# Self-attention over an image on one core: two of the eight exponential tiles of each half image are added on GpSimd

## The chip, the cores and the metric

One core of one Trainium2 chip. The metric is device microseconds of one execution. The profile below comes from one profiled execution of the kernel before; all its times are from the start of that execution's span unless a duration is meant.

## The reference

The input is 4 images of 256 channels by 32 x 32 places (1024 places each), all in float32. Cut to what matters:

```python
xg = group_norm(x, 32 groups)                     # over the 256 channels
qkv = einsum('oc,bcn->bon', w_qkv, xg[:, :128])   # 4 heads of 32 channels
attn = softmax(einsum('bhdn,bhdm->bhnm', q, k) * 32 ** -0.5, axis=-1)
o = einsum('bhnm,bhdm->bhdn', attn, v).reshape(B, 128, 1024)
o = einsum('oc,bcn->bon', w_proj, o)
o = batch_norm(o) * gamma + beta                  # over images and places
out = x + concatenate([o, xg[:, 128:]])
```

## The kernel before, in words

**Halves and steps.** For each image b the 1024 queries are cut into two halves n of 512 (a bank of PSUM holds 512 float32 per partition). A half has 8 steps m, one for each 128 keys, so an image has 16 steps g = 8n + m and the kernel 64 steps s. A half is also counted as f = 2b + n, from 0 to 7. In step s TensorE makes the scores of all 4 heads, 128 keys by 512 queries each (`scores`, L626), ScalarE takes their exponentials into slot s mod 8 of the ring `probs` (L439, one tile of 128 x 4 x 512, so 128x2048), and TensorE multiplies them with v into the one bank `ps_o` (`weigh`, L642).

**The denominators.** No maximum is subtracted. For the sums over the keys, VectorE adds the eight exponential tiles of a half into `acc` (`add`, L882): seven additions at m = 1 to 7, the first of them straight from two slots. In the last half only six tiles go this way (`ADDED_LAST`), so five additions; the last two tiles are added up by TensorE. TensorE then sums `acc` over the partitions with a product by ones (`sum_up`, L653, after the wait of L651; in the last half `last_part`, L660). The sums go on: ScalarE copies them out (`take_sums`, L419), a DMA brings them into columns (`turn_sums`, L303), VectorE takes the reciprocals (`invert`, L888), two DMAs through HBM spread them over the partitions (L309, L315), and VectorE multiplies the attention's output by them (`finish`, L896). TensorE projects the result (`project`, L596), ScalarE copies it, and VectorE takes its statistics (L901).

**What sets the order.** The order on each engine is written out by hand. TensorE in step s makes the scores of s + 1, weighs s - 1, and then does the one thing that `extra` (L241 to L258) puts on this step: a quarter of q or k (L561) or half of v (L586) of the next image, the projection of a finished half (at the first step of the next half), the sums of a finished half (at the second step, so behind the scores of step 2 and ahead of those of step 3), or the group means (`group_means`, L547 and L548). Seven banks go round in this order, and each use waits for whatever frees the bank seven uses before: exponentials, a copy, or for the means `g_mean` (L821) and `g_var` (L829) of VectorE. The step that is first to need q and k of the next image needs `xn`, which VectorE normalises (L844) at step 5 of image 0 for image 1, and at the start of image b for image b + 1.

VectorE goes through the steps (L919 to L956): at the last step of a half it does `finish` for the half before, ahead of its addition; after the addition of certain steps come statistics of y, `invert`, group statistics and variances (image 0 steps 3 to 5, image 1 step 14, image 2 steps 0 and 1), `channel_stats` of the skipped channels (L790, image 0, the last four steps) and the rows of the skipped channels (L856, image 2, steps 10 to 13).

GpSimd makes the constants, then takes the reciprocal roots of the variances of three groups of tiles (`reciprocal_roots`, L360, each waiting for its `g_var`), and at the end the checks of the sums' range (L367 to L373) and the root for the batch norm (L378). ScalarE, before it writes slot s mod 8 again, waits until TensorE has weighed the tile of s - 8 and VectorE has added it (L428 to L437).

Of the kernel before, what the change touches and what calls it, by code (L numbers as in the profile page):

```python
# [7 lines left out]
ALU = mybir.AluOpType  # L8
# [3 lines left out]
P = 128  # L12
HEADS = 4
# [3 lines left out]
BANK = 512  # L17
# [9 lines left out]
RING = 8  # L27
BANKS = 7
ADDED = 8
# [3 lines left out]
def conv_attention(nc: bass.Bass, x, w_qkv, w_proj, gamma, beta, out):  # L33
# [5 lines left out]
    NH = N // BANK  # L39
    MC = N // P  # L40
    STEPS = NH * MC
    ADDS = ADDED - 1
    SC = HEADS * BANK // P
    SCALE = float(D) ** -0.5

# [3 lines left out]
    with ExitStack() as ctx:  # L49
        def sb(name, shape, dt=F32):  # L50
            return ctx.enter_context(nc.sbuf_tensor(name, shape, dt))
# [29 lines left out]
        skip_part = sb("skip_part", [P, B])  # L81
        probs = sb("probs", [P, RING, HEADS, BANK])
        acc = sb("acc", [P, NH, HEADS, BANK])
        sums = sb("sums", [P, BANK])
        sums_c = sb("sums_c", [P, NH, SC])
        sums_all = sb("sums_all", [P, B * NH, SC])
# [49 lines left out]
        pv_done = sem("pv_done")  # L136
        o_taken = sem("o_taken")
        add_done = sem("add_done")
        sums_done = sem("sums_done")
        sums_taken = sem("sums_taken")  # L140
        last_sums = sem("last_sums")
# [51 lines left out]
        def adds_before(b, n):  # L193

            return (b * NH + n) * ADDS

        def qk_steps(b):

# [137 lines left out]
        @block.gpsimd  # L336
        def _(pool):
            nc.gpsimd.memset(half[:], -0.5).then_inc(const_made, 1)
            nc.gpsimd.memset(ones[:], 1.0).then_inc(const_made, 1)
            nc.gpsimd.memset(ident[:], 0.0).then_inc(const_made, 1)  # L340
            nc.gpsimd.memset(group_avg[:], 1.0 / GC).then_inc(const_made, 1)
            pool.wait_ge(const_made, 4)
            nc.gpsimd.affine_select(out=ident[:], in_=ident[:], compare_op=ALU.not_equal, fill=1.0, base=0,
                                    pattern=[[-1, P]], channel_multiplier=1).then_inc(const_made, 1)
            by_group = group_avg[:].rearrange("p (g c) -> p g c", c=GC)

            nc.gpsimd.affine_select(out=by_group, in_=by_group, compare_op=ALU.is_ge, fill=0.0, base=0,
                                    pattern=[[-GC, P // GC], [0, GC]], channel_multiplier=1).then_inc(const_made, 1)
            pool.wait_ge(const_made, 6)
            nc.gpsimd.affine_select(out=by_group, in_=by_group, compare_op=ALU.is_ge, fill=0.0, base=GC - 1,  # L350
                                    pattern=[[GC, P // GC], [0, GC]], channel_multiplier=-1).then_inc(const_made, 1)

            pool.wait_ge(const_made, 7)
            nc.gpsimd.tensor_tensor(centre[:], ident[:], group_avg[:], ALU.subtract).then_inc(const_made, 1)

            def reciprocal_roots(i):

                cols = NORMED[i]
                pool.wait_ge(var_ready, i + 1)
                nc.gpsimd.tensor_tensor(r0[:, cols], g_var[:, cols], half[:, cols], ALU.pow).then_inc(pow_done, 1)  # L360

            for i in range(3):
                reciprocal_roots(i)

            pool.wait_ge(rec_done, last_f)
            pool.wait_ge(sums_in, B * NH * DMA)
            nc.gpsimd.tensor_copy(sums_all[:, last_f], sums_c[:, last_f % NH]).then_inc(range_parts, 1)  # L367
            pool.wait_ge(range_parts, 1)
            flat = sums_all[:].rearrange("p f e -> p (f e)")
            nc.gpsimd.tensor_scalar(in_range[:, 0], flat, LEAST, None, ALU.is_ge).then_inc(range_parts, 1)  # L370
            nc.gpsimd.tensor_scalar(in_range[:, 1], flat, MOST, None, ALU.is_le).then_inc(range_parts, 1)
            pool.wait_ge(range_parts, 3)
            nc.gpsimd.tensor_tensor(in_range[:, 2], in_range[:, 0], in_range[:, 1], ALU.mult).then_inc(range_known, 1)  # L373

            def bn_root(times):

                pool.wait_ge(bn_var, times)
                nc.gpsimd.tensor_tensor(bn[:, 1:2], bn[:, 0:1], half[:, 0:1], ALU.pow).then_inc(bn_pow, 1)  # L378

            bn_root(1)  # L380
            with pool.If(needs_maxima(pool)):
                bn_root(2)

        @block.scalar
        def _(act):
# [40 lines left out]
            def exponentials(s):  # L426

                wait(act, scores_done, s + 1)  # L428
                if s >= RING:

                    wait(act, pv_done, s - (RING - 1))
                    image, step = divmod(s - RING, STEPS)
                    n, m = divmod(step, MC)
                    if m < added(image, n):
                        wait(act, add_done, adds_before(image, n) + max(m, 1))
                    else:
                        wait(act, sums_done, image * NH + n + 1)  # L437
                for h, at in groups[s]:
                    nc.scalar.activation(probs[:, s % RING, h:h + len(at)], banks[:, at[0]:at[-1] + 1], ACT.Exp,  # L439
                                         scale=SCALE).then_inc(exp_done, 1)  # L440
# [79 lines left out]
        def _(pe):  # L520
# [125 lines left out]
            def sum_up(b, n):  # L646

                dst = home("sums", b, n)
                bank_free("sums", b, n)

                wait(pe, add_done, adds_before(b, n) + (added(b, n) - 1))  # L651
                for h in range(HEADS):
                    made = nc.tensor.matmul(dst[h * D:(h + 1) * D], ones[:], acc[:, n, h], start=True, stop=True)  # L653
                made.then_inc(sums_done, 1)
# [48 lines left out]
            for s in steps:  # L703
                wait(pe, exp_done, exps[s + 1])
                for i in range(PIECES):
                    made = last_part(probs[:, s % RING], LAST_COLS[i], LAST_SUMS[i], s == steps[0], s == steps[-1])
                    if s == steps[-1]:
                        made.then_inc(last_sums, 1)
                if s == steps[0]:
                    wait(pe, add_done, adds_before(B - 1, NH - 1) + (ADDED_LAST - 1))  # L710
                    for i in range(PIECES):
                        last_part(acc[:, NH - 1], LAST_COLS[i], LAST_SUMS[i], False, False)
            for s in range(B * STEPS - 3, B * STEPS):
# [59 lines left out]
        def _(dve):  # L773
# [96 lines left out]
            def add(b, g):  # L870

                n, m = divmod(g, MC)
                f = b * NH + n
                if 1 <= m < added(b, n):
                    s = b * STEPS + g
                    if m > 1:
                        wait(dve, add_done, adds_before(b, n) + (m - 1))
                    else:
                        wait(dve, sums_done, f - 1)
                    wait(dve, exp_done, exps[s + 1])  # L880
                    old = probs[:, (s - 1) % RING] if m == 1 else acc[:, n]
                    nc.vector.tensor_tensor(acc[:, n], old, probs[:, s % RING], ALU.add).then_inc(add_done, 1)  # L882

            def invert(f):

# [164 lines left out]
```

## Time and profile before

| | us |
|---|---|
| median of 3 runs | 199.26 |
| lowest and highest run | 198.41 to 201.24 |
| the profiled execution | 198.43 |
| span of its profile | 196.7 |
| busy in the span: TensorE | 177.4 (90%) |
| VectorE | 167.0 (85%) |
| ScalarE | 155.3 (79%) |
| GpSimd | 8.9 (5%) |

The span is the stretch that the profile covers; the 1.7 us between it and the execution's time lie around it. A share of busy time is an average over the start, the 64 steps and the end. A line of a timeline is one instruction or a run of like ones (x3): start, duration, engine, source line, operation, what it writes and reads, and in brackets how long the engine was idle before and what ended the wait.

### The profile page before, as it was taken

Reading aid. Unit: us, or ns where it says so; the run is one execution under the profiler, and the core shown is the slowest. Engines: PE = TensorE matmul, PEld = TensorE weight load, DVE = VectorE, ACT = ScalarE, POOL = GpSimd, SP = SyncE. Lnnn points to the kernel's source line nnn. Section 1 sums busy time; section 2 is a strip of 40 time slices with the busy share of each in tenths; the row PEclk is TensorE's granted clock in tenths of the full one; section 3 lists DMA queues with packets and bytes.
Section 4 is the critical chain, followed back from the end, with each engine's and each line's share of the span. In section 5 each row is a group of like instructions: output and inputs, shape, how many; then the busy total and the mean of one; then the engine's idle time right before and its main releaser. Section 6 shows DMA issues by size and latency. Waiting matters only on the chain.

```text
span 196.7 us, 5087 instructions
## 1 busy us (share of the span) xinstructions
PE 177.4 (90%) x2168; PEld 51.4 (26%) x2168; DVE 167.0 (85%) x170; ACT 155.3 (79%) x207; POOL 8.9 (5%) x20
## 2 busy tenths in 40 slices
PE   4999999999999999999599999999999989999400
PEld 4934322223322221242122221242121112123100
DVE  1369999879999999597959989599998979996774
ACT  2149789989899898988579898989998997893383
POOL 4100050000000000000020000000000000000400
PEclk9999999999999999999999999999999999999965
DMA  5990000000100010000100010000300012015038
GB/s 160 354 392 4 3 0 3 0 5 9 53 0 5 0 36 22 3 2 13 45 0 4 1 51 7 3 3 21 144 3 2 7 53 110 2 35 210 28 120 311
DMA packets 6867, 10.95 MB, mean 56 GB/s; under 512 B 2748, under 2 KB 3260, under 8 KB 6844
## 3 DMA queue, kind: packets, MB, share of 16 engines
q1 hardware_dynamic: 6268, 10.28, 14.2%
q8 instruction: 18, 0.29, 0.6%
q10 hardware_dynamic: 576, 0.33, 0.6%
q14 instruction: 5, 0.04, 0.1%
HBM read 6.29 MB, written 4.25 MB: 54 GB/s over the span
## 4 chain that ended last, share of the span: by engine, by line
PE 71%; DVE 11%; DMA 8%; issue 3%; ACT 3%; POOL 2%; ACTq 0%; POOLq 0%; DVEq 0%
PE banks L626 28%; PE banks L642 24%; PE banks L561 5%; DMA rec<-rec_d 5%; DVE acc L882 5%; PE banks L586 3%; DVE y_sb L1027 3%; PE banks L653 3%; PE banks L532 2%; DMA rec_d<-rec_c 2%; PE banks L596 2%; ACT probs L439 2%; PE banks L573 2%; DMA sums_c<-sums 1%; DVE rec_last L963 1%
## 5 line engine op out<-in xcount | busy, mean ns | idle before, releaser
L439 ACT ACTIVATE probs<-banks 128x1024 f32<-128x1024 f32 (+2 forms) x148 | 125.4, 908 | 20.8 <-PE banks L626 18.9
L882 DVE TENSOR_TENSOR acc<-acc,probs 128x2048 f32<-128x2048 f32 x46 | 105.0, 2284 | 5.9 <-ACT probs L439 5.3
L626 PE MATMUL banks<-qk 32*64 32x512 f32 x1024 | 71.3, 613 | 2.4 <-DVE g_mean L821 2.3
L642 PE MATMUL banks<-probs,v_T 128*32 128x512 f32 x512 | 67.8, 604 | 0.0
L626 PEld LDWEIGHTS banks<-qk 32*64 32x64 f32 x1024 | 15.0, 130 | 47.5 <-ACT probs L439 33.2
L642 PEld LDWEIGHTS banks<-probs,v_T 128*32 128x32 f32 x512 | 10.4, 108 | 50.8 <-ACT probs L439 28.4
L882 DVE TENSOR_TENSOR acc<-probs 128x2048 f32<-128x2048 f32 x8 | 18.3, 2282 | 6.2 <-ACT probs L439 6.2
L790 DVE BATCH_NORM_STATS2 stats<-x_sb 128x6 f32<-128x512 f32 x16 | 10.2, 680 | 4.1 <-DMA x_sb<-in_x 4.1
L561 PE MATMUL banks<-xn,w_T 128*32 128x512 f32 x96 | 12.5, 592 | 0.0
L532 PE MATMUL banks<-ident,group_avg 128*128 128x128 f32 x32 | 6.4, 373 | 2.7 <-POOL group_avg L350 2.7
L360 POOL TENSOR_TENSOR r<-g_var,half 128x1 f32<-128x1 f32 (+2 forms) x3 | 4.5, 1489 | 94.7 <-DVE g_var L829 94.7
L586 PEld LDWEIGHTS banks<-w_T,xn 128*32 128x32 f32 x256 | 7.2, 110 | 5.1 <-issue 4.2
L586 PE MATMUL banks<-w_T,xn 128*32 128x128 f32 x256 | 8.5, 273 | 0.1
L596 PE MATMUL banks<-o_n,w_T 128*32 128x512 f32 x56 | 7.3, 594 | 1.1 <-ACT probs L439 1.1
L896 DVE TENSOR_TENSOR o_n<-o_raw,rec 128x512 f32<-128x512 f32 x7 | 4.8, 685 | 3.4 <-DMA rec<-rec_d 3.4
L653 PE MATMUL banks<-acc,ones 128*32 128x512 f32 x56 | 7.3, 592 | 0.0
L398 ACT COPY qk<-banks 128x512 f32<-128x512 f32 x12 | 7.2, 599 | 0.0
L532 PEld LDWEIGHTS banks<-ident,group_avg 128*128 128x128 f32 x32 | 5.9, 279 | 2.6 <-POOL group_avg L350 2.6
L1027 DVE TENSOR_TENSOR y_sb<-y_sb,x_sb 128x512 f32<-128x512 f32 x8 | 5.5, 692 | 1.2 <-ACT y_sb L516 1.1
L516 ACT ACTIVATE y_sb<-y_sb,bn 128x512 f32<-128x512 f32 x8 | 5.8, 801 | 1.0 <-DVE bn L994 1.0
L424 ACT COPY y_sb<-banks 128x512 f32<-128x512 f32 x7 | 4.3, 613 | 1.6 <-PE banks L596 1.6
L561 PEld LDWEIGHTS banks<-xn,w_T 128*32 128x32 f32 x96 | 3.1, 110 | 7.2 <-issue 6.9
(76 smaller groups left out, 75.6 us busy)
## 6 DMA issues: line engine op xcount, KB each, us to landing
x_sb<-in_x SPq DMA_DIRECT2D x7, 512.0 KB, 6.2
out<-x_sb SPq DMA_DIRECT2D x4, 512.0 KB, 2.6
out<-y_sb SPq DMA_DIRECT2D x8, 256.0 KB, 2.3
rec<-rec_d SPq DMA_DIRECT2D x7, 256.0 KB
x_sb<-in_x ACTq DMA_DIRECT2D x1, 256.0 KB, 3.5
x_sb<-in_x SPq DMA_DIRECT2D x1, 256.0 KB, 3.3
w_rows<-in_L_conv_w_qkv SPq DMA_DIRECT2D x1, 192.0 KB, 3.9
sums_c<-sums SPq DMA_DIRECT2D x8, 8.0 KB
```

The costliest lines, as they stand in the source:

```text
L398: nc.scalar.copy(qk[:, b % 2, j, n * BANK:(n + 1) * BANK], home("qk", b, i)).then_inc(qk_by_act, 1)
L439: nc.scalar.activation(probs[:, s % RING, h:h + len(at)], banks[:, at[0]:at[-1] + 1], ACT.Exp, scale=SCALE).then_inc(exp_done, 1)
L532: nc.tensor.matmul(banks[:, 0, 0:P], group_avg[:], ident[:], start=True, stop=True)
L561: made = nc.tensor.matmul(dst[strip], w_T[:, j, strip], xn[:, n * BANK:(n + 1) * BANK], start=True, stop=True)
L586: made = nc.tensor.matmul(dst[strip, i * P:(i + 1) * P], xn[:, keys], w_T[:, 2, :], start=True, stop=True)
L596: made = nc.tensor.matmul(dst[strip], w_T[:, 3, strip], o_n[:], start=True, stop=True)
L626: made = nc.tensor.matmul(banks[wide, into[h]], qk[rows, b % 2, 1, keys], qk[rows, b % 2, 0, n * BANK:(n + 1) * BANK], start=True, stop=True)
L642: made = nc.tensor.matmul(ps_o[rows], v_T[:, b % 2, m, rows], probs[:, s % RING, h], start=(m == 0), stop=(m == MC - 1))
L653: made = nc.tensor.matmul(dst[h * D:(h + 1) * D], ones[:], acc[:, n, h], start=True, stop=True)
L790: made = nc.vector.bn_stats(stats[:, i, n, :], x_sb[:, t, b, n * BANK:(n + 1) * BANK])
L882: nc.vector.tensor_tensor(acc[:, n], old, probs[:, s % RING], ALU.add).then_inc(add_done, 1)
L1027: nc.vector.tensor_tensor(y_sb[:, f, :], y_sb[:, f, :], x_sb[:, 0, b, n * BANK:(n + 1) * BANK], ALU.add)\
```

## The change

GpSimd adds the exponential tiles of steps 2 and 3 of each half into a tile of its own, `acc_pool`, once step 3's exponentials are there. VectorE skips the additions of steps 2 and 3 and, after the last step's addition of the half, adds `acc_pool` to `acc`. So VectorE makes six additions of a half where it made seven (four for five in the last half). The sums wait for that last addition. Slots 2 and 3 of the ring are freed by GpSimd's addition, the others by VectorE's as before. GpSimd's additions stand in its queue behind the reciprocal roots of the first two groups; the third group's roots come behind the addition of half 3.

```diff
--- before.py
+++ after.py
@@ -39,7 +39,7 @@
     NH = N // BANK
     MC = N // P
     STEPS = NH * MC
-    ADDS = ADDED - 1
+    ADDS = ADDED - 2
     SC = HEADS * BANK // P
     SCALE = float(D) ** -0.5
 
@@ -81,6 +81,7 @@
         skip_part = sb("skip_part", [P, B])
         probs = sb("probs", [P, RING, HEADS, BANK])
         acc = sb("acc", [P, NH, HEADS, BANK])
+        acc_pool = sb("acc_pool", [P, NH, HEADS, BANK])
         sums = sb("sums", [P, BANK])
         sums_c = sb("sums_c", [P, NH, SC])
         sums_all = sb("sums_all", [P, B * NH, SC])
@@ -136,6 +137,7 @@
         pv_done = sem("pv_done")
         o_taken = sem("o_taken")
         add_done = sem("add_done")
+        pool_added = sem("pool_added")
         sums_done = sem("sums_done")
         sums_taken = sem("sums_taken")
         last_sums = sem("last_sums")
@@ -194,6 +196,15 @@
 
             return (b * NH + n) * ADDS
 
+
+        BY_POOL_STEPS = (2, 3)
+
+        def adds_to(b, n, m):
+
+
+            last = m == added(b, n) - 1
+            return len([k for k in range(1, m + 1) if k not in BY_POOL_STEPS]) + last
+
         def qk_steps(b):
 
             return QK_FIRST if b == 0 else QK_LATER
@@ -359,8 +370,23 @@
                 pool.wait_ge(var_ready, i + 1)
                 nc.gpsimd.tensor_tensor(r0[:, cols], g_var[:, cols], half[:, cols], ALU.pow).then_inc(pow_done, 1)
 
-            for i in range(3):
-                reciprocal_roots(i)
+            def add_pair(f):
+
+                b, n = divmod(f, NH)
+                first, second = (b * STEPS + n * MC + m for m in BY_POOL_STEPS)
+
+                if b:
+                    wait(pool, add_done, adds_before(b - 1, n) + adds_to(b - 1, n, MC - 1))
+                wait(pool, exp_done, exps[second + 1])
+                nc.gpsimd.tensor_tensor(acc_pool[:, n], probs[:, first % RING], probs[:, second % RING], ALU.add)\
+                    .then_inc(pool_added, 1)
+
+            reciprocal_roots(0)
+            reciprocal_roots(1)
+            for f in range(B * NH):
+                add_pair(f)
+                if f == 3:
+                    reciprocal_roots(2)
 
             pool.wait_ge(rec_done, last_f)
             pool.wait_ge(sums_in, B * NH * DMA)
@@ -431,8 +457,10 @@
                     wait(act, pv_done, s - (RING - 1))
                     image, step = divmod(s - RING, STEPS)
                     n, m = divmod(step, MC)
-                    if m < added(image, n):
-                        wait(act, add_done, adds_before(image, n) + max(m, 1))
+                    if m in BY_POOL_STEPS:
+                        wait(act, pool_added, image * NH + n + 1)
+                    elif m < added(image, n):
+                        wait(act, add_done, adds_before(image, n) + max(adds_to(image, n, m), 1))
                     else:
                         wait(act, sums_done, image * NH + n + 1)
                 for h, at in groups[s]:
@@ -648,7 +676,7 @@
                 dst = home("sums", b, n)
                 bank_free("sums", b, n)
 
-                wait(pe, add_done, adds_before(b, n) + (added(b, n) - 1))
+                wait(pe, add_done, adds_before(b, n) + adds_to(b, n, added(b, n) - 1))
                 for h in range(HEADS):
                     made = nc.tensor.matmul(dst[h * D:(h + 1) * D], ones[:], acc[:, n, h], start=True, stop=True)
                 made.then_inc(sums_done, 1)
@@ -707,7 +735,7 @@
                     if s == steps[-1]:
                         made.then_inc(last_sums, 1)
                 if s == steps[0]:
-                    wait(pe, add_done, adds_before(B - 1, NH - 1) + (ADDED_LAST - 1))
+                    wait(pe, add_done, adds_before(B - 1, NH - 1) + adds_to(B - 1, NH - 1, ADDED_LAST - 1))
                     for i in range(PIECES):
                         last_part(acc[:, NH - 1], LAST_COLS[i], LAST_SUMS[i], False, False)
             for s in range(B * STEPS - 3, B * STEPS):
@@ -871,15 +899,19 @@
 
                 n, m = divmod(g, MC)
                 f = b * NH + n
-                if 1 <= m < added(b, n):
+                if 1 <= m < added(b, n) and m not in BY_POOL_STEPS:
                     s = b * STEPS + g
                     if m > 1:
-                        wait(dve, add_done, adds_before(b, n) + (m - 1))
+                        wait(dve, add_done, adds_before(b, n) + adds_to(b, n, m - 1))
                     else:
                         wait(dve, sums_done, f - 1)
                     wait(dve, exp_done, exps[s + 1])
                     old = probs[:, (s - 1) % RING] if m == 1 else acc[:, n]
                     nc.vector.tensor_tensor(acc[:, n], old, probs[:, s % RING], ALU.add).then_inc(add_done, 1)
+                    if m == added(b, n) - 1:
+                        wait(dve, add_done, adds_before(b, n) + adds_to(b, n, m) - 1)
+                        wait(dve, pool_added, f + 1)
+                        nc.vector.tensor_tensor(acc[:, n], acc[:, n], acc_pool[:, n], ALU.add).then_inc(add_done, 1)
 
             def invert(f):
```

## Rows read from the trace of the kernel before

**Rows 1.** The stretch 26 to 176 us: busy time of each engine, clock, DMA
```profile
26.00:176.00 150.00, 146.49 (x1798) 35.38 (x1787) 136.33 (x118) 131.97 (x175) 3.91 (x2) 1.00 0.06 20
```

**Rows 2.** Page, chain that ended last, share of the span by engine
```profile
PE 71%; DVE 11%; DMA 8%; issue 3%; ACT 3%; POOL 2%; ACTq 0%; POOLq 0%; DVEq 0%
```

**Rows 3.** Page, groups: line, engine, operation, count | busy, mean ns | idle before
```profile
L882 DVE TENSOR_TENSOR acc<-acc,probs 128x2048 f32<-128x2048 f32 x46 | 105.0, 2284 | 5.9 <-ACT probs L439 5.3
```

**Rows 4.** Timeline, GpSimd: start, us, line, operation, shapes [idle before]
```profile
2.68 0.45 POOL L354 TENSOR_TENSOR centre<-ident,group_avg 128x128 f32<-128x128 f32 x1
...
26.24 2.90 POOL L360 TENSOR_TENSOR r<-g_var,half 128x3 f32<-128x3 f32 x1 [17.26 <-DVE g_var L829]
101.29 1.01 POOL L360 TENSOR_TENSOR r<-g_var,half 128x4 f32<-128x4 f32 x1 [72.15 <-DVE g_var L829]
183.63 0.20 POOL L367 COPY sums_all<-sums_c 128x16 f32<-128x16 f32 x1 [81.33 <-DMA sums_c<-sums]
```

**Rows 5.** Timeline around 26 us, ScalarE and VectorE
```profile
25.57 1.94 ACT L439 ACTIVATE probs<-banks 128x1024 f32<-128x1024 f32 x2 [0.44 <-PE banks L626]
...
26.13 4.62 DVE L882 TENSOR_TENSOR acc<-acc,probs 128x2048 f32<-128x2048 f32 x2
```

**Rows 6.** Timeline, VectorE, image 0
```profile
31.61 0.81 DVE L844 TENSOR_SCALAR xn<-x_sb,g_mean,rstd 128x1024 f32<-128x1024 f32 x1
...
48.41 1.28 DVE L790 BATCH_NORM_STATS2 stats<-x_sb 128x6 f32<-128x512 f32 x2
```

**Rows 7.** Chain in order of time: start us, us, what
```profile
33.45 0.86 PE banks L561 x8
...
39.25 0.86 PE banks L653 x8
...
60.75 0.86 PE banks L653 x8
...
82.22 0.86 PE banks L653 x8
...
103.20 1.04 PE banks L626 x16
...
105.24 0.86 PE banks L653 x8
...
126.71 0.86 PE banks L653 x8
...
146.50 0.86 PE banks L653 x8
```

**Rows 8.** Timeline, second half of image 1
```profile
84.23 1.94 ACT L439 ACTIVATE probs<-banks 128x1024 f32<-128x1024 f32 x2 [0.42 <-PE banks L626]
...
89.19 2.29 DVE L882 TENSOR_TENSOR acc<-acc,probs 128x2048 f32<-128x2048 f32 x1 [0.38 <-ACT probs L439]
...
92.16 4.62 DVE L882 TENSOR_TENSOR acc<-acc,probs 128x2048 f32<-128x2048 f32 x2 [0.68 <-ACT probs L439]
...
97.53 0.68 DVE L896 TENSOR_TENSOR o_n<-o_raw,rec 128x512 f32<-128x512 f32 x1
...
97.88 1.12 PE L626 MATMUL banks<-qk 32*64 32x512 f32 x16 [2.31 <-DVE g_mean L821]
```

**Rows 9.** Timeline, VectorE, second half of image 2
```profile
139.60 0.81 DVE L856 TENSOR_SCALAR x_sb<-x_sb,skip_scale,skip_shift 128x1024 f32<-128x1024 f32 x1
```

**Rows 10.** Timeline, image 3 and the end
```profile
162.71 1.07 PE L596 MATMUL banks<-o_n,w_T 128*32 128x512 f32 x8 [1.07 <-ACT probs L439]
...
165.63 1.04 PE L653 MATMUL banks<-acc,ones 128*32 128x512 f32 x8
...
168.64 1.11 PE L626 MATMUL banks<-qk 32*64 32x512 f32 x16
...
176.92 1.07 PE L660 MATMUL banks<-acc,ones 128*32 128x256 f32 x16
...
179.47 3.36 DVE L963 RECIPROCAL rec_last<-banks 128x256 f32<-128x256 f32 x2
```

## Prediction, made before the change was run

> **What bounds the kernel now.** I read the busy times of the long middle stretch first, then the chain that ended last, the groups of instructions, and then the chain in order of time beside the timeline around each half image. From 26 to 176 us TensorE is busy 146.5 of 150 us at a granted clock of 1.00 (2.4 GHz), VectorE 136 and ScalarE 132 [rows 1]; the chain of waits gives TensorE 71% and VectorE 11% [rows 2]. TensorE sets the pace, in program order, and VectorE is just behind it: the group of its additions of 128x2048 has 46 at 2.28 us [rows 3] and eight more of the same size open a half each, 54 in all, 123 us. GpSimd is nearly idle. VectorE's work costs time only where TensorE meets a wait on it, and those places are few: per half image the column sums (L651 waits for the half's last addition) and the projection (it waits for finish); the bank that g_mean frees at 97.88, before which TensorE idles 2.31 us [rows 8]; and the end.
>
> **How the budget of a half is read.** TensorE goes from the sums of one half (0.86 us) straight to the scores of step 3 of the next half, so the time from those scores to the next sums is the distance of two rows of sums less 0.86 [rows 7, 10]. Call a half (image, half). The budgets are (0,1) 20.6, (1,0) 20.6, (1,1) 22.2, (2,0) 20.6, (2,1) 18.9, (3,0) 18.3. The exponentials of step 3 are ready 3.1 us after their scores began (82.22 + 0.86 = 83.08 to 84.23 + 1.94 = 86.17, [rows 7, 8]); with the step to the waiting engine, 3.2.
>
> **The change part by part.**
> (a) VectorE loses two additions (steps 2 and 3) and gains one per half: 2.3 us less in each of eight halves, 18 us in all. But what it loses lies in the early steps and what it gains lies behind the last exponential, after m=7 (m=5 in the last half) and ahead of the sums. From step 4 on there were four additions to the sums, now there are five. VectorE cannot bring this forward, for m=4 waits for its own exponentials; it wins only what it was late at m=4.
> (b) GpSimd gets one 128x2048 addition per half, from the moment step 3's exponentials are there. No row shows one. Bounds: VectorE's own 2.28 below; above, sixteen times the 0.45 us of the 128x128 subtraction, 7.2. I take a fixed part out: 16 columns took 0.20 and 128 took 0.45, 2.2 ns a column, so 0.45 + 1920 x 2.2 ns = 4.7 us [rows 4]. The Trainium skill (GPSIMD Engine Reference, section 3.1) gives 4.5 us for this very addition; by it the sum below would be 1.3 us less.
> (c) Whether it runs beside VectorE's additions decides. One row bears on it: the 128x3 power at 26.24 took 2.90 us where 128x4 took 1.01 [rows 4]. It began 0.1 us after an addition of VectorE (two of them, 26.13 to 30.75, [rows 5]), and 2.90 less about 0.9 is 2.0: it stood until that first addition ended, at 28.4. So GpSimd's reads and VectorE's additions of two SBUF tiles take turns, whole instruction by whole instruction. I extend that to a large GpSimd addition: while it runs, VectorE's addition waits. The Trainium skill (SBUF — State Buffer, "Who interferes with whom") says the same and adds that whichever issues first holds the shared port for its whole instruction. By that rule the time comes out as forecast here; the trace agrees for the one direction, and no row here shows VectorE as the one that waits. So by the row the change is a loss: 4.7 us taken from VectorE to save 2.3.
> With turns, VectorE needs from the scores of step 3: 3.2 + 4.7 (GpSimd first, since VectorE has nothing to add between m=1 and m=4) + five additions of 2.3 + 0.65 for finish (0.68 less its overlap, [rows 8]) = 20.05, against the budget. Extra work of VectorE between m=4 and the sums is added; the statistics and the inversion of the sums before m=4 hide beside GpSimd.
> (0,0): GpSimd's queue has the power of group 1 ahead of the addition. It began at 26.24 and follows VectorE's g_var; two additions ahead of that are gone, so I put it 1.5 us sooner, and with 0.9 for itself the addition can start at 25.6. But m=4 has the turn from 25.1 on, where its exponentials end (those of step 5, 25.57 + 1.94, end at 27.5, [rows 5]). So GpSimd 27.4 to 32.1, m=5 to 34.4, roots and normalise (0.95 + 0.81, [rows 6]) to 36.2. TensorE wants this xn at 33.45 [rows 7]: +2.8. m=6, m=7, final: 43.0, wanted at 39.25 + 2.8: +1.0. Sum +3.8.
> (0,1): 20.05 + three pairs of statistics that lie between (1.25 each, [rows 6]) = 23.8 against 20.6: +3.2.
> (1,0): 20.05 and 0.7 since m=1 is late, against 20.6: +0.1. (2,0): 20.05 against 20.6: 0.
> (1,1): the sums have room. But m=4 began at 89.19, and now m=4 to 6 start at 86.2 + 0.1 + 4.7 = 91.0 and end at 97.9 where they ended at 96.78 [rows 8]; the deviations and g_mean follow them, and TensorE goes on behind g_mean: +1.1 in its idle place. Then 0.85 for these, finish, m=7, final, normalise 3 and g_var, at 105.05: the scores at 103.20 + 1.1 [rows 7] take the bank that g_var frees: +0.75. Sum +1.85.
> (2,1): 20.05 + two skip rows of 0.8 [rows 9] = 21.65 against 18.9: +2.7.
> (3,0): 20.05 against 18.3: +1.7.
> (3,1): here m=4, m=5, final: 3.2 + 4.7 + 6.9 = 14.8 from the scores at 165.63 + 0.86, so 181.3 where TensorE wants acc at 176.92: +4.4. Two more groups of sums (1.05 each) put the last sums at 183.4; the reciprocal began at 179.47, held by finish: +3.9 of it shows [rows 10].
> Total 3.8 + 3.2 + 0.1 + 1.85 + 0 + 2.7 + 1.7 + 3.9 = 17.2 us. The profiled execution took 198.43 (196.7 span and 1.7 around it), so 215.6; the median of the runs, 199.26, is 0.4% higher, the profiled one lies at their lower end.
> (d) The rest costs nothing: ring slots 2 and 3 are wanted again seven steps (14 us or more) after step 3, GpSimd is done after 5 to 7; one more tile of 16 KB per partition; TensorE's work and the DMAs are as before. The granted clock stood at 1.00 through the 2.31 us idle place, so I give pauses of 1 to 4 us no price there; if it fell, the time would be longer still.
>
> **Bounds.** With turns and 2.28 for GpSimd's addition, m=4 is back at its exponentials and the sum is that of rival 1 and some 1.6 in (0,0): +4.6, 203. With 7.2 every half pays 2.5 more (2.0 in (2,0), which had room): +37, 235. I take 4.7 because a subtraction of the same engine is the nearest row, and VectorE's pace the farthest.
>
> **Rivals.**
> 1. No turns: both run beside each other, and the change ends on the other side, not slower by what can be told. For: the power's row is one row, and the addition of VectorE that followed it was not prolonged (two in 4.62). Against: 2.0 us of waiting that nothing else explains. Then GpSimd has until m=7, and m=4 starts at its exponentials, one step after step 3's, in place of 4.7: 2.9 with an extra product in the step (89.19 less 0.1 and 86.17, [rows 8]), 2.04 in the last image (165.63 + 0.97 to 168.64, [rows 10]). (0,1): 20.05 - 1.8 + 3.75 = 22.0 for 20.6, +1.4; (1,1): no change at g_mean, g_var +0.5; (2,1): 19.85 for 18.9, +0.95; (3,0): nothing is late, and the inversion comes 2.5 to 3.5 us sooner since two additions ahead of it are gone, so the projection's wait of 1.07 [rows 10] goes, -1.0; (3,1): 3.2 + 2.04 + 6.9 = 12.1, acc at 178.6, +1.2 after finish. Sum +3.0: 201.4, 1.5% over, within 2%. It decides where the additions of steps 4 to 7 keep 2.28 us each.
> 2. Turns, but it is always GpSimd that waits, as in the one row: VectorE's m=4 to 7 go ahead, GpSimd uses the gaps, and only the final addition stands behind it. Port time until the sums is the same, so the sums pay the same, but xn in (0,0) and g_mean in (1,1) aren't late: 2.0 and 1.2 less, 212.4. Speaks for it: the row; against: between m=1 and m=4 GpSimd finds the port free.
> 3. A gain by over 2% would need 4 us of waits on VectorE to go. The chain has VectorE at 11%, but most of this is the end, which the change doesn't shorten, or waits of a different cause. I see 1.0 us to win.
>
> **How the numbers follow.** Turns with GpSimd first at 4.3 to 5.2 us: 0.60 (212 to 219). GpSimd the one that waits, or a sharing in part: 0.14 (205 to 213). A longer GpSimd addition: 0.05 (over 220). No turns: 0.17 (200 to 203). A gain: 0.04. The range goes from 201, which takes in the middle of rival 1, to 223, 0.9 us more per half than I took, and leaves under 2 in 10 out. A change of 2% is about what a measurement of this kernel tells from none; 198.43 + 2% is 202.4. Faster 0.04, within 17 in 100, slower 0.79.
>
> **What would show it.** In the profile after: VectorE's additions x46 in place of 54; eight GpSimd additions of 4.5 to 5 us starting at step 3's exponentials; the additions at m=4 longer by 2 to 2.7 us, or started so much later, so the mean of the group well over 2.28; TensorE idle in front of the sums of (0,1), (2,1), (3,0) and of the last sums, and in front of the first xn product of image 1; sums in (1,0) and (2,0) on time. Wrong would be: every addition at 2.28 us while GpSimd adds (rival 1); GpSimd additions of 7 us and more with VectorE undisturbed (rival 2); a GpSimd addition much longer or shorter than 4.7.

## The result, and the profile after

The kernel after takes 215.81 us (median of 10 runs, 215.43 to 217.88) beside 199.37 for the kernel before: 1.0877 times as long, interval 1.0837 to 1.0918. The forecast was 215.6. The profiled execution after took 216.65 us; its span is 214.9. The ratios here and below leave out executions that took over 1.5% longer than the fastest of the same kernel.

The page of the profile after: the busy times, the chain by engine, and the groups beside which [rows 2, 3] can be read.

```profile
PE 182.2 (85%) x2168; PEld 51.7 (24%) x2168; DVE 168.7 (78%) x162; ACT 156.0 (73%) x207; POOL 45.3 (21%) x28
...
PE 50%; DVE 33%; issue 8%; ACT 6%; POOL 1%; DVEq 0%; POOLq 0%; ACTq 0%
...
L910 DVE TENSOR_TENSOR acc<-acc,probs 128x2048 f32<-128x2048 f32 x30 | 83.3, 2778 | 18.4 <-ACT probs L467 18.0
...
L381 POOL TENSOR_TENSOR acc_pool<-probs 128x2048 f32<-128x2048 f32 x8 | 38.5, 4813 | 108.8 <-ACT probs L467 108.8
...
L914 DVE TENSOR_TENSOR acc<-acc,acc_pool 128x2048 f32<-128x2048 f32 x8 | 18.3, 2292 | 0.3
...
L919 DVE COPY sums_all<-sums_c 128x16 f32<-128x16 f32 x7 | 5.1, 732 | 6.2 <-DMA sums_c<-sums 6.2
```

VectorE makes 46 additions for 54 (30 of the kind above, 8 that open a half, 8 final ones), yet it is busy 168.7 us where it was 167.0. The mean of the 30 went from 2.28 to 2.78, and VectorE's share of the chain from 11% to 33%. The chain now goes through the additions, and TensorE waits.

Where the additions became longer is seen beside GpSimd. Its timeline (before: [rows 4]):

```profile
24.52 0.86 POOL L371 TENSOR_TENSOR r<-g_var,half 128x3 f32<-128x3 f32 x1 [15.69 <-DVE g_var L857]
25.35 6.45 POOL L381 TENSOR_TENSOR acc_pool<-probs 128x2048 f32<-128x2048 f32 x1
46.85 4.56 POOL L381 TENSOR_TENSOR acc_pool<-probs 128x2048 f32<-128x2048 f32 x1 [15.05 <-ACT probs L467]
71.16 4.58 POOL L381 TENSOR_TENSOR acc_pool<-probs 128x2048 f32<-128x2048 f32 x1 [19.75 <-ACT probs L467]
...
182.72 4.55 POOL L381 TENSOR_TENSOR acc_pool<-probs 128x2048 f32<-128x2048 f32 x1 [16.38 <-ACT probs L467]
```

And VectorE's, at the same moments:

```profile
25.09 8.86 DVE L910 TENSOR_TENSOR acc<-acc,probs 128x2048 f32<-128x2048 f32 x2 [0.64 <-ACT probs L467]
...
49.77 3.79 DVE L910 TENSOR_TENSOR acc<-acc,probs 128x2048 f32<-128x2048 f32 x1 [3.13 <-ACT probs L467]
...
71.70 4.07 DVE L919 COPY sums_all<-sums_c 128x16 f32<-128x16 f32 x1
...
185.16 6.60 DVE L910 TENSOR_TENSOR acc<-acc,probs 128x2048 f32<-128x2048 f32 x2 [2.80 <-ACT probs L467]
```

Read the ends. GpSimd's second addition ends at 46.85 + 4.56 = 51.41; VectorE's addition of m=4 got its exponentials at 49.77 and ended at 53.56, 2.15 after GpSimd, about what it takes alone (2.28). It was started and stood. In the first half GpSimd is the one that stood: 6.45 us, for m=4 held VectorE's turn from 25.09 to 27.4; then the next addition stood until GpSimd's end at 31.8. The third pair was not forecast: a copy of 128x16, 0.17 us elsewhere, stood 4.07 us beside GpSimd. The power that took 2.90 us in [rows 4] now takes 0.86: it began at 24.52, when no addition of VectorE was running.

TensorE's waits, in order of time (before: [rows 7, 8, 10]):

```profile
35.76 1.07 PE L589 MATMUL banks<-xn,w_T 128*32 128x512 f32 x8 [2.46 <-DVE xn L872]
...
42.61 1.06 PE L681 MATMUL banks<-acc,ones 128*32 128x512 f32 x8 [0.85 <-DVE acc L914]
...
66.79 1.06 PE L681 MATMUL banks<-acc,ones 128*32 128x512 f32 x8 [1.42 <-DVE acc L914]
...
105.02 1.12 PE L654 MATMUL banks<-qk 32*64 32x512 f32 x16 [3.21 <-DVE g_mean L849]
...
157.49 1.06 PE L681 MATMUL banks<-acc,ones 128*32 128x512 f32 x8 [1.42 <-DVE acc L914]
...
194.13 1.93 PE L688 MATMUL banks<-acc,ones 128*32 128x256 f32 x16 [4.22 <-DVE acc L914]
```

Every bracket here names one of the places of the forecast: xn, the sums, g_mean, the last acc. What each half added, from the starts of the sums' products in the two timelines (after less before, and the step from one half to the next; the after's first weighing came 0.15 us sooner, which is taken out in the first line; the chain of [rows 7] has the same starts some 0.18 later):

| | before | after | later by | this half | forecast |
|---|---|---|---|---|---|
| sums (0,0) | 39.07 | 42.61 | 3.54 | +3.7 | +3.8 |
| sums (0,1) | 60.57 | 66.79 | 6.22 | +2.7 | +3.2 |
| sums (1,0) | 82.04 | 88.29 | 6.25 | 0.0 | +0.1 |
| sums (1,1) | 105.06 | 113.78 | 8.72 | +2.5 | +1.85 |
| sums (2,0) | 126.53 | 135.25 | 8.72 | 0.0 | 0 |
| sums (2,1) | 146.31 | 157.49 | 11.18 | +2.5 | +2.7 |
| sums (3,0) | 165.63 | 178.42 | 12.79 | +1.6 | +1.7 |
| last acc | 176.92 | 194.13 | 17.21 | +4.4 | +4.4 |
| the last additions (L1027, L1059) | 188.38 | 206.84 | 18.46 | +1.25 | -0.5 |

The last line of the table rests on these two, of VectorE before and after:

```profile
188.38 5.63 DVE L1027 TENSOR_TENSOR y_sb<-y_sb,x_sb 128x512 f32<-128x512 f32 x8 [1.09 <-ACT y_sb L516]
```

```profile
206.84 5.61 DVE L1059 TENSOR_TENSOR y_sb<-y_sb,x_sb 128x512 f32<-128x512 f32 x8 [0.90 <-ACT y_sb L544]
```

Two lines were forecast too short, (1,1) and the last. Both lie behind TensorE's longest pauses. Windows of the profile after (time, PE, PEld, DVE, ACT, POOL, granted clock, DMA share, GB/s), behind g_mean and around the last acc:

```profile
105.00:108.00 3.00, 2.98 (x26) 0.80 (x26) 2.96 (x3) 1.77 (x3) 0.00 (x0) 0.74 0.00 0
108.00:111.00 3.00, 3.00 (x29) 0.85 (x33) 2.69 (x3) 1.04 (x2) 0.23 (x1) 0.69 0.00 0
...
190.00:194.00 4.00, 0.00 (x0) 0.00 (x0) 3.97 (x3) 0.74 (x1) 0.00 (x0) 0.72 0.62 239
194.00:198.00 4.00, 3.87 (x36) 1.78 (x40) 1.69 (x3) 0.10 (x1) 0.00 (x0) 0.50 0.00 1
```

The same stretch before, behind the pause that ended at 97.88:

```profile
98.00:101.00 3.00, 3.00 (x42) 0.80 (x41) 3.00 (x3) 1.91 (x3) 0.00 (x0) 1.00 0.00 0
```

Before, the clock stayed at 1.00; after, it fell behind one of 3.21 us, and to 0.50 (1.2 GHz) behind the 4.22 us ahead of acc.

### The profile page after: what moved, and what is told of

Read it like the earlier page. It is cut to its first block, busy times and chain, and to the rows that moved or that the text cites. A ratio compares the mean times of both kernels' runs of the same rounds, so it can differ in the third digit from the quotient of the medians.

```text
span 214.9 us, 5086 instructions
## 1 busy us (share of the span) xinstructions
PE 182.2 (85%) x2168; PEld 51.7 (24%) x2168; DVE 168.7 (78%) x162; ACT 156.0 (73%) x207; POOL 45.3 (21%) x28
## 4 chain that ended last, share of the span: by engine, by line
PE 50%; DVE 33%; issue 8%; ACT 6%; POOL 1%; DVEq 0%; POOLq 0%; ACTq 0%
DVE acc L910 20%; PE banks L654 19%; PE banks L670 15%; DVE acc L914 5%; ACT probs L467 5%; PE banks L589 4%; PE banks L681 3%; DVE y_sb L1059 3%; PE banks L560 2%; PE banks L688 2%; PE banks L614 2%; PE banks L624 2%; PE banks L601 1%; DVE stats L818 1%; PE banks L576 1%
## 5 line engine op out<-in xcount | busy, mean ns | idle before, releaser
L910 DVE TENSOR_TENSOR acc<-acc,probs 128x2048 f32<-128x2048 f32 x30 | 83.3, 2778 | 18.4 <-ACT probs L467 18.0
L654 PE MATMUL banks<-qk 32*64 32x512 f32 x1024 | 72.1, 619 | 3.3 <-DVE g_mean L849 3.2
L670 PE MATMUL banks<-probs,v_T 128*32 128x512 f32 x512 | 68.8, 613 | 0.0
L381 POOL TENSOR_TENSOR acc_pool<-probs 128x2048 f32<-128x2048 f32 x8 | 38.5, 4813 | 108.8 <-ACT probs L467 108.8
L910 DVE TENSOR_TENSOR acc<-probs 128x2048 f32<-128x2048 f32 x8 | 18.2, 2279 | 1.6 <-ACT probs L467 1.6
L914 DVE TENSOR_TENSOR acc<-acc,acc_pool 128x2048 f32<-128x2048 f32 x8 | 18.3, 2292 | 0.3
L919 DVE COPY sums_all<-sums_c 128x16 f32<-128x16 f32 x7 | 5.1, 732 | 6.2 <-DMA sums_c<-sums 6.2
L371 POOL TENSOR_TENSOR r<-g_var,half 128x1 f32<-128x1 f32 (+2 forms) x3 | 2.4, 815 | 34.5 <-DVE g_var L857 34.5
L445 ACT COPY sums<-banks 128x512 f32<-128x512 f32 x7 | 4.1, 590 | 5.3 <-PE banks L681 5.3
```

Of the source, the lines that this page charges most:

```text
L381: nc.gpsimd.tensor_tensor(acc_pool[:, n], probs[:, first % RING], probs[:, second % RING], ALU.add)\
L654: made = nc.tensor.matmul(banks[wide, into[h]], qk[rows, b % 2, 1, keys], qk[rows, b % 2, 0, n * BANK:(n + 1) * BANK], start=True, stop=True)
L670: made = nc.tensor.matmul(ps_o[rows], v_T[:, b % 2, m, rows], probs[:, s % RING, h], start=(m == 0), stop=(m == MC - 1))
L914: nc.vector.tensor_tensor(acc[:, n], acc[:, n], acc_pool[:, n], ALU.add).then_inc(add_done, 1)
```

## The experiments

Two theories stood against each other: that GpSimd's reads and VectorE's additions exclude each other and the time of both adds up (turns), and that the loss comes from the longer chain of waits, with the final addition behind the last exponentials. A time without mark is a median; a ratio is to the kernel before in the same chip's runs.

**1. GpSimd's work nearly taken out, the waits kept.**

```diff
-nc.gpsimd.tensor_tensor(acc_pool[:, n], probs[:, first % RING], probs[:, second % RING], ALU.add)
+nc.gpsimd.tensor_tensor(acc_pool[:, n, 0, 0:16], probs[:, first % RING, 0, 0:16],
+                        probs[:, second % RING, 0, 0:16], ALU.add)
```

> The kernel after, but GpSimd adds only the first 16 columns of each pair (128x16 for 128x2048); every wait, the order and VectorE's six additions stay. Leaves out of the denominators: nearly all of steps 2 and 3. Theory (turns): GpSimd's 0.2 us takes nothing from VectorE, so only the later final addition is left, worked out before at +3.0: 201.4, 200 to 203, and all additions of VectorE near 2.28. Rival (it is the longer chain of waits, the addition behind the last exponentials, and not GpSimd's reads): stays at 213 to 217.

Measured 203.03, ratio 1.0226 (1.0155 to 1.0297), the upper edge of the expectation. (The rest of `acc_pool` is set to zero once, ahead of GpSimd's first addition, here and in the fourth kernel.) All but some 2% of the 8.8% go with GpSimd's work, and VectorE's 30 additions are back at 2289 ns in the mean, while every wait of the change is still there. Most of the rest is the final addition: (0,1) +1.2, (2,1) +0.85, (3,0) -0.8 and the last acc +2.45, by the same reading as in the table above, for +1.4, +0.95, -1.0 and +1.7 in the forecast's first rival; and (1,1) +1.5 for +0.5. TensorE's rows there say why, its pause being as long as before, 2.31 us:

```profile
98.24 2.01 PE L656 MATMUL banks<-qk 32*64 32x512 f32 x16 [2.31 <-DVE g_mean L851]
100.18 1.68 PE L672 MATMUL banks<-probs,v_T 128*32 128x512 f32 x8
```

Behind it the scores took 2.01 us where [rows 8] have 1.12: the granted clock was 0.84 from 96 to 99 us and 0.59 from 99 to 102. It fell here and did not in the kernel before, behind a pause of the same length.

**2. GpSimd's work beside the kernel before, with nobody waiting for it.**

```diff
+wait(pool, exp_done, exps[b * STEPS + n * MC + 4])
+first, second = (x_sb[:, 0, 2 * j:2 * j + 2].rearrange("p b n -> p (b n)") for j in range(2))
+nc.gpsimd.tensor_tensor(acc_pool[:, n], first, second, ALU.add).then_inc(pool_added, 1)
```

> The kernel before with its seven additions, and beside it GpSimd adds two tiles of the input (128x2048, never written while it runs) into a tile that nobody reads, once per half when step 3's exponentials are there. Nobody waits for it. Theory (turns): VectorE loses 4.6 us in each half and saves none; a half then needs 7 additions, 4.6, finish and the other work, 22.4 to 25.6 us where it has 19 to 23: +26 by the same budgets, 225, 215 to 230, with some of VectorE's additions 4 to 7 us long. Rival (the waits added by the change cost, not the reads): 199.4, additions at 2.28.

Measured 231.08 (227.62 to 236.72), just above the upper edge of the expectation; ratio 1.1498 (1.1394 to 1.1602). The expectation counted VectorE's work alone, and this kernel's granted clock was 0.90 in the mean where the kernel before has 0.98; what that cost was not taken apart. No wait joins the additions of the two engines, and they have no tile in common. VectorE in this kernel, and GpSimd beside it:

```profile
47.43 6.68 DVE L900 TENSOR_TENSOR acc<-acc,probs 128x2048 f32<-128x2048 f32 x1 [0.61 <-ACT probs L457]
```

```profile
47.41 4.56 POOL L370 TENSOR_TENSOR acc_pool<-x_sb 128x2048 f32<-128x2048 f32 x1 [12.89 <-ACT probs L457]
```

GpSimd began 0.02 us sooner, and VectorE's addition took 6.68 us: 4.54 until GpSimd's end and 2.14 for itself. This settles what the row of [rows 4] showed in one direction only: VectorE stands too, for the whole of GpSimd's instruction.

**3. The same beside the kernel before, but GpSimd only writes.**

```diff
-nc.gpsimd.tensor_tensor(acc_pool[:, n], first, second, ALU.add).then_inc(pool_added, 1)
+nc.gpsimd.memset(acc_pool[:], 0.0).then_inc(pool_added, 1)
```

> As the kernel that adds beside the kernel before, but GpSimd only writes: it sets both halves of the tile (128x4096) to zero, 3 to 4 us at a guess from the 0.10 and 0.20 us of 8 and 128 columns, at the same moments. Theory (it is the reads that take turns): 199.4, within 1%, VectorE's additions at 2.28. Rival (any long GpSimd instruction takes its turn, writes too): 215 and more, additions of 4 us and more.

Measured 205.18, ratio 1.0317 (1.0263 to 1.0371): neither. The additions kept their time, and the memset took 3.51 us:

```profile
L899 DVE TENSOR_TENSOR acc<-acc,probs 128x2048 f32<-128x2048 f32 x46 | 105.0, 2283 | 6.7 <-ACT probs L456 6.2
...
L369 POOL MEMSET acc_pool<- 128x4096 f32 x8 | 28.1, 3514 | 109.7 <-ACT probs L456 109.7
```

But other work of VectorE stood beside it. The memsets began at 45.30 and 134.35; VectorE's timeline:

```profile
47.49 1.35 DVE L904 COPY sums_all<-sums_c 128x16 f32<-128x16 f32 x1
...
134.25 4.16 DVE L873 TENSOR_SCALAR x_sb<-x_sb,skip_scale,skip_shift 128x1024 f32<-128x1024 f32 x1
```

The copy ended at 48.84, the memset at 48.82. The skip row, 0.81 us in [rows 9], took 4.16, and the sums of (2,1) came 5.0 us later: 3.3 is the standing row, and the other 1.7 lies behind the pause of 3.11 us that it gave TensorE ahead of the projection, where the granted clock was 0.52 (152 to 155 us). In (1,1) the clock fell too, to 0.54 from 100 to 103 us, behind a pause of 2.31 us, and cost 1.6. So two things: an addition of two SBUF tiles stands beside GpSimd's reads and not beside its writes; a copy or scaling from SBUF to SBUF stands beside its writes, and, by the copy at 71.70 in the profile after, beside an addition of GpSimd as well. That it is GpSimd's reads that VectorE's additions stand for is inferred from the pair of experiments 2 and 3, for GpSimd's addition both reads and writes. My theory was right about the additions and missed the rest of VectorE's work. The Trainium skill (SBUF — State Buffer, "Who interferes with whom") has both: two-input instructions contend with GpSimd's reads alone, copies and scalings in a two-port mode with any GpSimd instruction. These traces agree.

**4. Half the size.**

```diff
+nc.gpsimd.tensor_tensor(acc_pool[:, n, 0:2], probs[:, first % RING, 0:2], probs[:, second % RING, 0:2],
+                        ALU.add).then_inc(pool_added, 1)
```

> The kernel after, but GpSimd adds only two heads of the four (128x1024). Leaves out of the denominators: steps 2 and 3 of two heads. Theory (turns): the addition takes 2.4 us and is over, but for 0.4 us in the last image, when step 4's exponentials come, so nearly all of the loss goes: 202.5, 201 to 205. Rival (both run at once and slow each other in proportion to what GpSimd moves): half way between the first kernel here and the kernel after, 208 to 209.

Measured 203.20, ratio 1.0211 (1.0123 to 1.0299), as with 16 columns. GpSimd's addition of 2.48 us in the mean is over by the time step 4's exponentials come, in all halves but the first, and VectorE's 30 additions are back at 2297 ns:

```profile
L912 DVE TENSOR_TENSOR acc<-acc,probs 128x2048 f32<-128x2048 f32 x30 | 68.9, 2297 | 21.7 <-ACT probs L469 21.4
...
L381 POOL TENSOR_TENSOR acc_pool<-probs 128x1024 f32<-128x1024 f32 x8 | 19.8, 2480 | 111.6 <-ACT probs L469 111.5
```

So the loss isn't in proportion to what GpSimd moves: the first 2.4 us of a half fall into VectorE's gap between m=1 and m=4 and cost nothing, the next 2.1 us make the difference from 2.1% to 8.8%. In the first half the zeroing of `acc_pool` holds GpSimd's addition back to 29.13, a small scaling of VectorE then stands beside it (1.78 us for 0.16), and (0,0) pays 1.1 us; this part of the 2.1% is the experiment's own.

**5. The same work in four pieces.**

```diff
+for h in range(HEADS):
+    nc.gpsimd.tensor_tensor(acc_pool[:, n, h], probs[:, first % RING, h], probs[:, second % RING, h],
+                            ALU.add).then_inc(pool_added, 1)
```

> The kernel after, with GpSimd's addition cut into four instructions of one head each (128x512); same work. Theory (they take turns, instruction by instruction, and the time of both adds up): the additions at m=4 wait for one piece at most, under 3.5 us each, pieces of GpSimd wait for VectorE's additions in their turn, and the time hardly changes: 216, 213 to 218. Rival (the loss comes from the long instruction alone): VectorE is let in between the pieces and most of the loss goes, 203 to 208.

Measured 216.18, ratio 1.0915 (1.0834 to 1.0997), no better than the whole. VectorE's addition of m=4 in half (0,1) and GpSimd's four pieces:

```profile
48.93 2.97 DVE L911 TENSOR_TENSOR acc<-acc,probs 128x2048 f32<-128x2048 f32 x1 [3.14 <-ACT probs L468]
```

```profile
46.01 7.03 POOL L382 TENSOR_TENSOR acc_pool<-probs 128x512 f32<-128x512 f32 x4 [11.79 <-ACT probs L468]
```

m=4 stood 0.7 us, not 1.5, but the four pieces took 7.03 us for 4.56, for the fourth piece stood behind the addition. The engines change turns between instructions, and the sum of both is what has to fit: which of the two stands makes little difference here. The second rival, in which it is always GpSimd that waits, was out with the profile after: VectorE's addition of m=4 stood in six halves, and its copy in a seventh.

**6. The same amount, elsewhere.** GpSimd adds steps 0 and 1, VectorE goes on from that sum, and no final addition is made.

```diff
-if 1 <= m < added(b, n):
+if 1 + by_pool(f) <= m < added(b, n):
...
+    if m == 2 and by_pool(f):
+        wait(dve, sums_done, f - 1)
+        wait(dve, pool_added, f)
...
+old = probs[:, (s - 1) % RING] if m == 1 else acc_pool[:, n] if m == 2 and by_pool(f) else acc[:, n]
```

> The kernel before, and in halves (0,1) to (3,0) GpSimd adds the same amount, 128x2048 once per half, but steps 0 and 1, and VectorE's addition of step 2 goes on from that sum: six additions for seven and no final one behind the half; the first and last half stay with VectorE. Theory (turns: what counts is whether VectorE's work and GpSimd's 4.6 us together fit into the time to the sums): from the scores of step 1 a half has 24 to 26 us for 22.4 and its other work; late only in front of xn of image 2 (+1.2, its normalising falls beside GpSimd), in (2,1) (+1.9) and (3,0) (+0.1): 201.5, 199 to 204. Rival (4.6 us of GpSimd a half cost some 2 us wherever they stand): 211 to 216.

Measured 204.05, ratio 1.0250 (1.0184 to 1.0316), just above what was expected and far from the rival. By the sums' starts (1,0) paid +1.4, (2,1) +1.75 and (3,0) +0.2, as worked out; (1,1) paid 3.4 where nothing was expected: the pause ahead of its scores was 0.6 longer (2.90 us), and behind it the scores took 2.02 us and the next ones 1.96, at a granted clock of 0.50 (100 to 103 us) and 0.56 (103 to 106), so the clock again. The profiled execution took 204.88, the longest of the four; the shortest took 201.60, and whether the clock fell there by as much is not shown. What (1,0) paid is xn of image 2, standing beside GpSimd:

```profile
60.97 3.40 DVE L870 TENSOR_SCALAR xn<-x_sb,g_mean,rstd 128x1024 f32<-128x1024 f32 x1
```

GpSimd's 4.56 us cost 2.5% where they stand at the start of six halves with no addition behind, and 8.8% where the change puts them in eight; neither gains.

**7. TensorE kept busy in the two long pauses.**

```diff
+if s == 2 * STEPS:
+    wait(pe, *freed[at - BANKS])
+    keep_busy(10, banks[:, at % BANKS, 0:P])
...
+    bank_free("count", 0, 0)
+    keep_busy(16, home("count", 0, 0)[:, 0:P])
     wait(pe, add_done, adds_before(B - 1, NH - 1) + adds_to(B - 1, NH - 1, ADDED_LAST - 1))
```

> The kernel after, with products of constants on TensorE in its two longest pauses (10 ahead of the scores that wait for g_mean, 16 ahead of the last acc), which nobody reads. Theory (the granted clock fell behind these pauses, to 0.74 and 0.50 in the profile after, and that is what the forecast left out): the stretch from those scores to the scores before the sums of (2,0)'s steps goes back from 6.9 to 5.3 us and the end loses 1.5 less: 3 us less, 212.7, 211.5 to 214. Rival (those stretches are long because of waits on VectorE): no change, 215 to 217.

The median was 217.37 (213.81 to 217.66, four runs), too wide for a verdict, so it was run again:

> The same kernel as the one with products of constants in TensorE's pauses, in more rounds, since its four times lay between 213.8 and 217.7. Theory (clock): the interval of its ratio lies under the kernel after's 1.0877, at 1.070 to 1.082. Rival: at 1.085 and above.

Measured 215.31, ratio 1.0875 (1.0833 to 1.0917): the time is that of the rival. In the trace the products did what they should. Windows behind the first pause and behind the last acc (granted clock in the third column from the end):

```profile
104.00:107.00 3.00, 2.44 (x34) 0.81 (x39) 3.00 (x6) 1.23 (x2) 0.00 (x0) 1.00 0.00 0
107.00:110.00 3.00, 2.88 (x32) 0.56 (x32) 2.97 (x3) 2.63 (x5) 0.00 (x0) 1.00 0.02 5
194.00:198.00 4.00, 4.00 (x56) 1.43 (x45) 3.23 (x2) 0.74 (x2) 0.00 (x0) 1.00 0.00 0
```

The last additions of VectorE begin at 203.71 for 206.84, 2.8 us sooner when the first weighing's 0.33 is taken off. But from there to the end of the span it takes 9.5 us for 8.1, and the output's DMAs land after 2.6 us in the median for 2.0. Why they do is open; no run here takes it apart. Part of the 2.8 may also be the choice of executions: the profiled one of the kernel after took 0.8 us more than its median, this one 0.25 less.

With the clock held, TensorE's next wait in (1,1) can be seen:

```profile
110.48 1.12 PE L657 MATMUL banks<-qk 32*64 32x512 f32 x16 [0.59 <-ACT probs L467]
```

The bracket names exponentials, but those had ended at 110.08; g_var, whose bank these scores take, was there at 110.37. The forecast had a wait of 0.75 for g_var at this place.

**8. What the pauses pointed to: the kernel before, in another order.** The pause at 97.88 is one addition of VectorE standing ahead of g_mean in its queue. And in the first kernel above the pause of 1.07 us ahead of the projection of the last image ([rows 10]) is gone, and (3,0) gains 0.8: the inversion of the sums no longer stands behind the additions of m=2 and 3. (In the kernel after itself nothing of this is left: VectorE comes late to `finish`, and the pause is 1.06.) Both can be had without GpSimd. First g_mean alone:

```diff
+if b == 1 and g == 14:
+    group_deviations(2)
 add(b, g)
...
-if b == 1 and g == 14:
-    group_deviations(2)
```

> The kernel before with one move: at step 14 of image 1 VectorE makes the deviations and g_mean ahead of that step's addition and not behind it. Theory (the pause at 97.88 is VectorE's addition of m=6 in front of g_mean): 2.2 us less, 196.6 beside 198.8, 195.5 to 197.5. Rival (TensorE would wait there for exponentials all the same): 198.8.

Measured 196.10, ratio 0.9893 (0.9832 to 0.9954), a gain of 1.1%, as expected. Then the statistics of y and `invert` ahead of the addition of m=3 as well:

```diff
+if b and g == 3:
+    y_statistics(f - 2)
+    invert(f - 1)
+if g == MC + 3:
+    invert(f)
 add(b, g)
```

> As the kernel with g_mean first, and in every half the statistics of y and the inversion of the sums ahead of the addition of m=3, as the change brought it about by dropping that addition. Theory (the inversion behind the additions of m=2 and 3 is what kept the projection of the last image waiting, and what the change won there): 1.07 us at that projection and some 0.5 at the end, 195.0, 194 to 196.5. Rival (the sums' columns come too late, and VectorE's additions then wait for a DMA): no better than with g_mean first alone.

Measured 193.97, ratio 0.9805 (0.9754 to 0.9855), a little under what was expected and the best of all kernels here. TensorE in it, at the two places (no bracket: it waited for nothing):

```profile
95.45 1.12 PE L626 MATMUL banks<-qk 32*64 32x512 f32 x16
...
159.42 1.04 PE L596 MATMUL banks<-o_n,w_T 128*32 128x512 f32 x8
```

## Why the prediction came out, step by step

- **What bounds.** That VectorE's work costs time only at a few waits of TensorE held: each bracket shown from the profile after is one of the places named, and the halves with room, (1,0) and (2,0), paid nothing.
- **The turns.** Shown by the second kernel above, where no wait and no tile joins the engines' additions, and by the first, where all waits stay and 6 of the 8.8% go. That GpSimd goes first, since VectorE has nothing to add between m=1 and m=4, held in seven halves; in (0,0) the order was as forecast. VectorE's addition of m=4 stood 1.5 to 2.5 us, where 2 to 2.7 was forecast.
- **The price of GpSimd's addition.** 4.7 us from two short rows; 4.55 to 4.58 where it had the turn at once. The Trainium skill (GPSIMD Engine Reference, section 3.1) has 4.5. The forecasts for (0,1), (2,1) and (3,0) came out 0.1 to 0.5 too large: 0.14 of that is this price, the rest the other durations of the sum, which were rounded up.
- **g_var in (1,1).** Missed. g_mean's share was 0.9 (TensorE's pause 3.21 for 2.31), forecast 1.1. The wait for g_var, +0.75, didn't come: g_var was there at 110.69, and the scores that need its bank came at 111.85 behind a projection. In its place the stretch between took 1.6 us more (105.02 to 111.85 for 97.88 to 103.13), at a clock of 0.74 and 0.69. The slower stretch hid the wait: with the clock held, in the seventh experiment, TensorE stood 0.59 us there.
- **No price for pauses.** Missed, in (d): "pauses of 1 to 4 us no price". The clock fell behind 3.21 and 4.22 us, and in the experiments behind 2.31 (the first, third and fourth) and 2.90 (the sixth). The 1.00 behind 2.31 us in the kernel before was one pause in one execution, too little for that step. In the last line of the table it is 1.25 for -0.5: with the clock at 0.50 the products behind the last acc took 1.93 us for 1.07. What it costs in the end isn't settled: with the clock held the stages came back, the time did not.
- **The waiting copy.** Not seen: the inversion of the sums was to hide beside GpSimd. In (1,0) its copy stood 4.07 us; it cost nothing there, as the half had room.
- **The sum.** 17.2 us forecast, 18.2 by the spans, 16.4 by the medians, some 17.4 by the ratio. The median's agreement to 0.2 us is in part luck, closer than the steps: five terms were 0.1 to 0.5 too large, two places 0.65 and 1.75 too small, and the profiled execution of the kernel before lies 0.9 under its median, that of the one after 0.8 above.

## What to carry to other kernels

Work moved from VectorE to an idle GpSimd is not off VectorE's path where both read SBUF: count the time of both as one queue, and look where in the step that queue has a gap. An addition that comes back behind the last input lengthens the chain by itself (here some 2%, a fallen clock included), whoever makes the rest. Before work is moved, read which instruction of the busy engine stands ahead of what others wait for: two moves in VectorE's order gave 2% with no work moved.

## What was not expected of the hardware

- A copy of 128x16 from SBUF to SBUF on VectorE took 4.07 us beside a GpSimd addition, and a scaling of 128x1024 took 4.16 us beside a memset that reads nothing; additions of two tiles beside that memset kept 2.28 us.
- Waiting instructions show as long ones, not as idle time before: VectorE was busy 168.7 us with eight additions fewer.
- Behind a pause of TensorE of 2.31 us the granted clock stayed at 1.00 in the kernel before, and fell in three others behind a pause of the same length (scores of 1.73 to 2.02 us for 1.12).
